# Folding W_o's last rows into the ffn matrix, an open output bank, and a reordered start and hand-over in a two-attention kernel

**Profile.** The page is one execution under the profiler, slowest core; times in us unless marked ns, Lnnn a source line. Parts: engine busy times, 40 slices in busy tenths (PEclk is TensorE's granted clock), DMA queues, the critical chain, the costliest instruction groups (busy, mean ns, idle before and its releaser), DMA issues.

```text
span 271.6 us, 6355 instructions; the slowest of 8 cores (268.6 to 271.6 us)
## 1 busy us (share of the span) xinstructions
PE 236.4 (87%) x2417; PEld 158.1 (58%) x2417; DVE 178.8 (66%) x466; ACT 133.0 (49%) x218; POOL 75.9 (28%) x100
## 2 busy tenths in 40 slices
PE   0999999999999897798496989899999999889964
PEld 0896587888677564544153545465565555556543
DVE  3531330688647979858989799779899899043124
ACT  3683120033663554844326344466575676744640
POOL 4001000000041526749938323261222221210200
PEclk9999999999999999999777799799999999999989
DMA  5999920000001928503904661000000000000011
GB/s 160 271 306 353 329 95 1 19 0 2 1 0 32 207 52 197 93 0 84 208 3 110 148 114 27 4 2 2 3 3 2 3 4 2 1 2 1 2 39 39
DMA packets 21071, 19.86 MB, mean 73 GB/s; under 512 B 7986, under 2 KB 20018, under 8 KB 20914
## 3 DMA queue, kind: packets, MB, share of 16 engines
q1 hardware_dynamic: 21042, 19.46, 28.0%
HBM read 10.37 MB, written 0.52 MB: 40 GB/s over the span
## 4 chain that ended last, share of the span: by engine, by line
PE 58%; DVE 19%; ACT 8%; issue 5%; POOL 4%; DMA 3%; SPq 1%; POOLq 0%; DVEq 0%; ACTq 0%
PE ps L884 11%; PE ps L1002 10%; PE ps L959 9%; PE ps L1018 7%; DVE pm L719 7%; PE ps L1028 5%; PE ps L866 4%; PE ps L1044 3%; PE ps L1078 3%; DVE ps L716 2%; DMA qst<-hml 2%; ACT region_p L606 2%; PE ps L938 2%; DVE region_p L692 2%; ACT hml L504 1%
## 5 line engine op out<-in xcount | busy, mean ns | idle before, releaser
L606 ACT ACTIVATE region_p<-ps 128x1024 f32<-128x1024 f32 (+3 forms) x96 | 69.2, 773 | 53.9 <-PE ps L1002 53.6
L719 DVE TENSOR_REDUCE pm<-ps 128x1 f32<-128x512 f32 x96 | 62.6, 686 | 10.7 <-PE ps L959 9.5
L959 PE MATMUL ps<-region_k,qst 96*32 96x512 bf16 (+3 forms) x640 | 49.1, 368 | 12.7 <-DMA qst<-hml 5.8
L429 POOL TENSOR_TENSOR region_p<-region_p,seen 128x128 int32<-128x128 int32 x64 | 28.6, 456 | 87.1 <-ACT region_p L606 87.1
L1002 PE MATMUL ps<-qst,region_k 98*128 98x256 bf16 (+7 forms) x384 | 40.1, 248 | 1.9 <-ACT region_p L606 1.7
L1018 PE MATMUL ps<-region_p,vu 128*17 128x256 f32 (+7 forms) x768 | 40.7, 332 | 0.5 <-ACT region_p L606 0.4
L1002 PEld LDWEIGHTS ps<-qst,region_k 98*128 98x128 bf16 x384 | 30.3, 100 | 13.4 <-ACT region_p L606 6.1
L959 PEld LDWEIGHTS ps<-region_k,qst 96*32 96x32 bf16 x640 | 14.6, 96 | 31.9 <-DVE pm L716 16.5
L716 DVE CUSTOM_DVE_ANT_0 ps<-ps,masks 128x128 f32<-128x128 f32 (+1 forms) x64 | 31.0, 495 | 3.2 <-PE ps L959 2.9
L1018 PEld LDWEIGHTS ps<-region_p,vu 128*17 128x17 f32 x768 | 20.7, 100 | 16.8 <-issue 3.2
L381 POOL TENSOR_TENSOR region_p<-region_p,region_r 128x1024 f32<-128x1024 f32 x4 | 9.4, 2358 | 68.0 <-ACT region_p L488 68.0
(11 more groups left out here) (112 smaller groups left out, 285.1 us busy)
## 6 DMA issues: line engine op xcount, KB each, us to landing
region_k<-hml SPq DMA_DIRECT2D x24, 256.0 KB, 3.5
region_r<-in_rope SPq DMA_DIRECT2D x1, 2048.0 KB, 15.4
x<-in_x SPq DMA_DIRECT2D x3, 512.0 KB, 9.3
qst<-hml SPq DMA_DIRECT2D x24, 64.0 KB, 3.1
region_k<-in_wvT_a SPq DMA_DIRECT2D x1, 1024.0 KB, 14.6
region_k<-in_wkT_a SPq DMA_DIRECT2D x1, 1024.0 KB, 15.4
region_k<-in_woT_a SPq DMA_DIRECT2D x1, 1024.0 KB, 15.8
region_k<-in_wq_a SPq DMA_DIRECT2D x1, 1024.0 KB, 17.8
```

The costliest lines, as they stand in the source:

```text
L429: pool.tensor_tensor(tile, tile, seen[:, :].unsqueeze(1).to_broadcast([P, HG, OT]), ALU.mult).then_inc(hid_ok, 1)
L606: act.activation(prob[:, s % SLOTS_P, :, off:], ps[:, bank:bank + 2, :].rearrange("p b (h t) -> p (b h) t", t=QB)[:, :, off:], ACT.Exp, sc ...
L719: dve.tensor_reduce(to, bank, AX.X, ALU.max).then_inc(mx_done, 1)
L959: last = pe.matmul(ps[h * COLS:(h + 1) * COLS, bank, 0:keys], qst[0:KROWS, u * HG + h, (j * GT + a) * OT:(j * GT + a + 1) * OT], kst[0:KRO ...
```

**Old kernel.**

| | before |
|---|---|
| time, median of 3 runs | 274.81 us |
| profiled execution's own time | 273.4 us |
| span of its slowest core | 271.6 us |
| TensorE (PE) busy | 236.4 us, 87% |
| VectorE (DVE) busy | 178.8 us, 66% |
| ScalarE (ACT) busy | 133.0 us, 49% |
| GpSimd (POOL) busy | 75.9 us, 28% |
| chain that ended last | PE 58%, DVE 19%, ACT 8%, issue 5%, POOL 4%, DMA 3% |

**Reference program.**

```
x = x + linear_attention(layernorm(x))     # 16 heads of 64: q (k^T v) W_o, no softmax
x = x + ffn(layernorm(x))                  # x W^T + (x summed over 4 groups of 64 columns) disha
x = x + causal_attention(layernorm(x))     # 16 heads of 16, rotary, biases, softmax, W_o and b_o
x = x + ffn(layernorm(x))
```

**Change tried.**

- Head: the first two tiles are normalized ahead of the other two of their group; the product with W_v goes to other banks, so that it no longer waits for the last eviction of turned tiles; the product with W_o is made of 64 x 64 quarters without the zero half of kvT, and W_q's rows are loaded in the matching order; m is made one half of its rows at a time, and the first token product starts on the first half.
- Middle: rest(1) goes from VectorE to GpSimd; sines(3) and rotated(3) of GpSimd go into the first steps of the attention; the shift of two norms is four operations on one column each; the DMAs of block 0's maxima are issued by ScalarE.
- Maxima: in the tiles on the diagonal of the first two groups the mask is added by TensorE, and VectorE takes a plain maximum; the split of the maxima into two bf16 parts is done after the turn, on 16 partitions, and no longer before it. The order of the later tiles changes.
- End: in the last block W_o's last 128 rows are turned and multiplied with weff; the ffn of the context's first half is accumulated into a bank that stays open; after the last context only the products with W_o and with the folded matrix are left, and neither waits for the other.

```diff
+        pool.wait_ge(layer_in, LAYER)
+        pool.tensor_copy(hide_q[:, :], masks[:, GTOK - P:GTOK]).then_inc(hide_ok, 1)
...
         cosines(0)
         cosines(1)
         low(0)
+        rest(1)
         low(1)
         cosines(2)
         sines(2)
         rotated(2)
+        rest(2)
         cosines(3)
-        rest(2)
-        sines(3)
         low(2)
-        rotated(3)
...
+            if s == 2:
+                sines(3)
+            if s in (4, 6):
+                rotated(3, slice(s // 2 - 2, s // 2 - 1))
+            if s == 8:
                 rest(3)
...
         turned_third(2)
         high(1)
+        keys(2)
         middle(1)
-        keys_queries(2)
+        queries(2)
         third_norm(3)
         act.activation(sd[:, CLOSE, 1:2], eps[:, :], ACT.Exp).then_inc(table_ok, 1)
         turned_third(3)
         values(2)
-        keys_queries(3)
+        keys(3)
+        queries(3)
         high(2)
-        values(3)
+        act.wait_ge(mx_done, MAX_INDEX["rows", 0] + 1)
+        for h in range(HG):
+            act.dma_start(qst[KROWS:SROWS, h, 0:QB], m_row[:, 0, h * OT:(h + 1) * OT]).then_inc(m_first, 16)
+        values(3, (0,))
+        middle(2)
+        values(3, (1,))
...
+        def scale_and_shift(ln, g, tiles=slice(0, GT)):
             e = LN[ln, g]
-            scale_of(e)
+            scale_of(e, tiles)
             dve.wait_ge(rs_ok, SCALE[ln, g] + 1)
-            dve.scalar_tensor_tensor(nb[:, e, :], mv[:, e, :, 0], -1.0, rs[:, e, :], ALU.mult, ALU.mult).then_inc(nb_ok, 1)
+            if ln == 3 and g >= 2:
+
+                for j in range(GT):
+                    last = dve.tensor_scalar(nb[:, e, j:j + 1], mv[:, e, j, 0:1], rs[:, e, j:j + 1], -1.0, ALU.mult, ALU.mult)
+                last.then_inc(nb_ok, 1)
+            else:
+                dve.scalar_tensor_tensor(nb[:, e, tiles], mv[:, e, tiles, 0], -1.0, rs[:, e, tiles], ALU.mult, ALU.mult
+                                         ).then_inc(nb_ok, 1)
...
-                    keys = (a + 1) * P
+                keys = (a + 1) * P if c == j else GTOK
+                if c == j and j >= 2:
                     dve.tensor_tensor_reduce(bank[:, 0:keys], bank[:, 0:keys], mask_q[:, GTOK - keys:], 1.0, 3 * NEG,
                                              ALU.add, ALU.max, to).then_inc(mx_done, 1)
                 else:
-                    dve.tensor_reduce(to, bank, AX.X, ALU.max).then_inc(mx_done, 1)
+                    dve.tensor_reduce(to, bank[:, 0:keys], AX.X, ALU.max).then_inc(mx_done, 1)
             elif item[0] == "rows":
-                dve.tensor_copy(m_row[:, item[1], :], bank[0:2 * JA, 0:P // 2].bitcast(BF16)).then_inc(mx_done, 1)
...
+                elif what == "wo turned":
+                    dve.tensor_copy(wo_turned, bank[:, 0:D]).then_inc(mx_done, 1)
+                elif what == "wo ffn":
+                    dve.tensor_copy(wo_ffn, bank[:, 0:D]).then_inc(mx_done, 1)
...
-            dve.tensor_reduce(nm[:, n, :], pm[:, n, :, :], AX.X, ALU.max, negate=True).then_inc(nm_ok, 1)
-            dve.wait_ge(nm_ok, 3 * n + 1)
-            dve.tensor_copy(nmb[:, n, 0, :], nm[:, n, :]).then_inc(nm_ok, 1)
-            dve.wait_ge(nm_ok, 3 * n + 2)
-            dve.tensor_tensor(nmb[:, n, 1, :], nm[:, n, :], nmb[:, n, 0, :], ALU.subtract).then_inc(nm_ok, 1)
-
+            dve.tensor_reduce(nm[:, n, :, :], pm[:, n, :, :].unsqueeze(1).to_broadcast([P, 2, JA, GROUPS]), AX.X, ALU.max,
+                              negate=True).then_inc(nm_ok, 1)
...
-        dve.wait_ge(wo_ok, 1)
         for t in range(2):
-            to = x3T[:, :, QB + t * P:QB + (t + 1) * P]
-            dve.tensor_tensor(to, ps[:, TB, :].rearrange("p (c t) -> p c t", c=KC)[:, :, t * P:(t + 1) * P], to,
-                              ALU.add).then_inc(x3_ok, 1)
-        dve.wait_ge(wo_ok, 2)
-        dve.tensor_tensor(xo[:, 2:4, :], ps[:, TB + 1, :].rearrange("p (t d) -> p t d", t=2), xo[:, 2:4, :], ALU.add).then_inc(x3_ok, 1)
-        dve.wait_ge(x3_ok, 3)
+            dve.wait_ge(wo_ok, t + 1)
+            dve.tensor_tensor(xo[:, 2 + t, :], ps[:, TB + t, t * D:(t + 1) * D], xo[:, 2 + t, :], ALU.add).then_inc(x3_ok, 1)
+        dve.wait_ge(x3_ok, 2)
         statistics(CLOSE, lambda j: xo[:, j, :], range(2, 4), CLOSE * GT + 2)
-        finish(1, lambda t: ps[:, MB + t, t * D:(t + 1) * D])
+        finish(1, lambda t: ps[:, YB, t * D:(t + 1) * D])
...
         def attend_linear(g):
-            residual("x", g, xnT1[:, :, g * GTOK:(g + 1) * GTOK], m_sb)
+            if g == 0:
+                pe.wait_ge(m_act, 1)
+                pe.matmul(ps[:, TB, 0:D], xnT1[:, 0, 0:P], m_sb[:, 0, :], start=True, stop=False)
+                pe.wait_ge(m_dve, 1)
+                pe.matmul(ps[:, TB, 0:D], xnT1[:, 1, 0:P], m_sb[:, 1, :], start=False, stop=True)
...
+                                     kst[0:KROWS, u * HG + h, c * GTOK:c * GTOK + keys], start=True, stop=(c != j or j >= 2))
+                if c == j and j < 2:
+                    for h in range(HG):
+                        last = pe.matmul(ps[h * COLS:(h + 1) * COLS, bank, a * P:keys], ident_b[:, 0:OT], hide_q[:, :],
+                                         start=False, stop=True)
             elif item[0] == "rows":
                 n = item[1]
-                pe.wait_ge(nm_ok, 3 * n + 3)
-                last = pe.transpose(ps[0:2 * JA, bank, 0:P // 2].bitcast(BF16), nmb[:, n, :, :].rearrange("p o n -> p (o n)"),
-                                    ident_b[:, :])
+                pe.wait_ge(nm_ok, n + 1)
+                last = pe.transpose(ps[0:2 * JA, bank, 0:P], nm[:, n, :, :].rearrange("p o n -> p (o n)"), ident[:, :])
...
+                elif what == "wo turned":
+                    for c in range(KC):
+                        last = pe.transpose(ps[:, bank, c * P:(c + 1) * P], wo[:, KC - 1, c * P:(c + 1) * P], ident[:, :])
+                elif what == "wo ffn":
+                    for c in range(KC):
+                        last = pe.matmul(ps[:, bank, 0:D], wo_turned[:, c * P:(c + 1) * P], weff[:, c, :],
+                                         start=(c == 0), stop=(c == KC - 1))
...
-            if n == 0:
-                pe.wait_ge(tr_sb, TR[1, GROUPS - 1] + 2)
             for c, k in ((1, 0), (1, 1), (0, 0), (0, 1)):
                 if n == 0 and c == 0:
                     pe.wait_ge(flip_sb, 1)
-                last = pe.matmul(ps[:, 2 * n + c, :], g_sb[:, k, c * P:(c + 1) * P], wvT_a[:, k, n * GTOK:(n + 1) * GTOK],
+                last = pe.matmul(ps[:, T1B[n] + c, :], g_sb[:, k, c * P:(c + 1) * P], wvT_a[:, k, n * GTOK:(n + 1) * GTOK],
...
         pe.wait_ge(wk_in, 16)
+        pe.wait_ge(tr_sb, TR[1, GROUPS - 1] + 2)
...
-            for r in range(4 * n, 4 * n + 4):
-                last = pe.matmul(ps[:, r // 2, (r % 2) * D:(r % 2 + 1) * D], kvT[:, r, :], woT_a[:, r, :], start=True, stop=True)
-                if r % 2 == 1:
-                    last.then_inc(u_ok, 1)
-        pe.wait_ge(wq_in, 16)
+            for i in (2 * n, 2 * n + 1):
+                for part, heads in enumerate(((0, 2), (3, 1))):
+                    for to, head in enumerate(heads):
+                        rows, r = slice(head % 2 * DKA, (head % 2 + 1) * DKA), 2 * i + head // 2
+                        last = pe.matmul(ps[to * DKA:(to + 1) * DKA, 2 * part + n, (i % 2) * D:(i % 2 + 1) * D],
+                                         kvT[rows, r, :], woT_a[rows, r, :], start=True, stop=True)
+                    if i % 2 == 1:
+                        last.then_inc(u_ok, 1)
+        pe.wait_ge(wq_in, 16 * 4)
         pe.wait_ge(weffc_ok, 1)
-        for r in range(PAIRS):
-            if r % 2 == 0:
-                pe.wait_ge((u_act, u_dve)[r // 2 % 2], r // 4 + 1)
-            for c in range(KC):
+        for c in range(KC):
+            for i, r in enumerate((0, 1, 4, 5, 2, 3, 6, 7)):
+                if c == 0 and i % 2 == 0:
+                    pe.wait_ge((u_act, u_dve)[i // 2 % 2], i // 4 + 1)
                 last = pe.matmul(ps[:, KB + c, 0:D], wq_a[:, r, c * P:(c + 1) * P], u_sb[:, r, :],
-                                 start=(r == 0), stop=(r == PAIRS - 1))
-        last.then_inc(m_ok, 1)
-        pe.wait_ge(m_act, 1)
-        pe.wait_ge(m_dve, 1)
+                                 start=(i == 0), stop=(i == PAIRS - 1))
+            last.then_inc(m_ok, 1)
 
         attend_linear(0)
...
+            if s == PARTIAL_STEP:
+
+                pe.wait_ge(mx_done, MAX_INDEX["wo turned", 1] + 1)
+                for t in range(2):
+                    for c in range(KC):
+                        pe.matmul(ps[:, YB, t * D:(t + 1) * D], x3T[:, c, QB + t * P:QB + (t + 1) * P], weff[:, c, :],
+                                  start=(t == 0 and c == 0), stop=False)
...
         transposes(0, 1, lambda j: vals[:, j, :], range(KC - 1, KC)).then_inc(c_tr, 1)
         pe.wait_ge(c_sb, 1)
-        for c in range(KC):
```

(98 more changed lines are left out.)

77 lines of the change are left out of this document (43 added, 34 removed).

**Outcome.** Change in run time: -3.6%.

The changed kernel takes 264.57 us (median of six runs, 263.57 to 266.45) against 274.80 us for the kernel before on the same chip: ratio 0.9638, 95% interval 0.9596 to 0.968, faster by 10.2 us. Some executions of the kernels here fall into a slower state, with a lower granted clock on the cores of a die (of before one took 300.37 us, and with the mask on VectorE again two of four took 296 us and more); they are left out of every ratio. The profiled execution of after spans 262.7 us, that of before 271.6 us.

The account below looks back on a forecast made before the run. TensorE, 87% busy, was taken to bound the kernel. Head 3, hand-over 4 and end 1.8, less 1 for folding and 1 for the mask, gave 6.8 us, some 8 with the clock: 266.5 us, range 262.5 to 271.0.

Parts of the forecast that it names:

- the side: Whole kernel: faster by over 0.5%, chance 0.88; within 0.5% 0.06, slower 0.06.
- The head: Before the attention: W_v waits less, W_o drops its zero half, first pair and m start earlier; 3 us, all on the chain.
- The hand-over to the attention: Start of the attention: VectorE's small operations no longer stretch beside GpSimd; 5 us, counted as 4 us.
- TensorE's stall: At the hand-over: TensorE idled 3.58 us behind a VectorE subtraction stretched to 2.80 us; the change removes that subtraction.
- four short operations in place of a stretched one: At the hand-over: the stretched shift of 2.10 us becomes four short operations, some 1.4 us less.
- GpSimd's moved work: Steps 2 to 6: sines(3) and rotated(3) may hold up some hidings, so 4 us counted instead of 5.
- The clock: A little less throttling of TensorE in the hand-over's stretch lifts the gain from 6.8 to some 8 us.
- Takes this operation away and moves the addition: At the hand-over: the change removes VectorE's 8-column subtraction and moves GpSimd's 2.87 us addition; part of the 4 us.
- The mask's matmuls: Mask matmuls added on TensorE: estimated to cost 1 us on the chain.
- The end: After the last context: the new order adds W_o's sum right behind its first matmuls; some 1.8 us gained.
- about 2 us of TensorE work, half hidden: Last block's steps: turning and folding add about 2 us of TensorE work, half hidden, counted as 1 us lost.

**Why the prediction was right on the side, and short on the size.**

The main cause of the 10.2 us is that VectorE no longer splits the row maxima of the scores by operations from SBUF to SBUF, which waited for GpSimd while TensorE stood and then ran at a lower clock. With that split put back alone, and all the rest of the change kept, the kernel takes 275.23 us, as long as before (274.63 us); the changed kernel takes 264.57 us. With GpSimd's order put back alone it takes 265.80 us, and no other part that was put back alone adds more than some 2 us. The 10.7 us of that first run are not the price that the split had before: there its operations for the first block of the attention also meet GpSimd and last 2.60 and 2.26 us, where before both took 0.17 us while GpSimd idled.

- **The head, forecast at 3 us, was right where it ends, and did not come through whole.** The lead is 2.9 us at the first turn behind the matrix m (53.39 to 50.48 us): 0.8 us is there when the product with W_v begins, and the product with W_o in quarters falls from 3.72 to 1.96 us in the timelines. The Trainium skill, TensorEngine Tiling (Array Packing), The Solution, has the 128x128 array reconfigured into 4 independent tiles of 64x64. This trace agrees: 16 quarters took 1.96 us, 0.12 us each, and 8 whole products had taken 3.72 us, 0.47 us each. The forecast put all of the lead on the chain; at step 2 of the attention's 96 steps 0.4 us of it is left on the slowest cores (1.6 us by the medians of the 8 cores), and the head was not undone by itself.
- **The hand-over to the attention, forecast at 4 us from VectorE's stretched operations, was right in its mechanism, and in its size by luck in part.** The 4 us were made of 3.6 us for TensorE's stall, 1.4 us for four short operations in place of a stretched one, and 1 us off for GpSimd's moved work. The stall alone gave 3.75 us: before, step 4's exponential came 7.34 us behind step 2's, and after, 3.59 us. The short operations are 1.5 us shorter (0.58 for 2.10 us), but as the lead shrank up to step 2, their gain is not seen; so it is in part luck that the sum of the three is near 3.75.
- **The clock, forecast at 1.2 us, and the order of the maxima's tiles, which the forecast left out, are where the sum fell short.** Between step 4 and step 80 the lead grows by another 6.2 us: 1.9 us up to step 16, 2.1 us up to step 32, 2.2 us up to step 80. TensorE's clock fell in and after the stall (means of 0.58, 0.57 and 0.52 in the stretches 132 to 136, 136 to 140 and 146 to 152 us), while it is 1.00 there now. On the slowest core a second stall of 2.21 us stood in the trace before, behind a subtraction of 2.50 us beside a GpSimd operation of 2.61 us, and the forecast counted only the first; on the other seven cores that subtraction took 0.17 us. The order of the later tiles is worth 2.4 to 3.2 us of the steps up to 80, since with the old order alone they take that much longer on each of the 8 cores; 1.2 us of it lies in steps 32 to 80. How the rest divides was not settled.
- **"Takes this operation away and moves the addition": the first half did most of it.** By the times the new order of GpSimd is worth 1.2 us, the operations taken away 10.7 us (275.23 less 264.57). The prices do not add up to the gain: with GpSimd's order put back alone, steps 0 to 32 take 2.6 to 3.8 us longer, with the split put back alone 4.5 to 8.2 us, and before they took 5.5 to 6.9 us longer than now.
- **The mask's matmuls, forecast to cost 1 us, were misjudged in sign.** With the mask on VectorE again the kernel takes about 2 us more (ratio 0.9725 against 0.9638). VectorE is spared a readout of 0.14 us for each of 32 tiles, but the trace does not show VectorE as the limit there: the loss lies in steps 0 to 16, with VectorE less busy (20.0 to 23.2 of 25 us on the 8 cores, for 23.3 to 24.0) and TensorE's mean granted clock at 0.77 to 0.93 in 125 to 150 us, where it is 1.00 with the mask on TensorE; steps 16 to 80 take the same time in both. Why the clock falls there without these matmuls was not tested.
- **The end, forecast at 1.8 us gained, gains 2.1 us; "about 2 us of TensorE work, half hidden" was the step that failed.** The fold and the open bank put 3.5 us of TensorE work into the last block, since the half of the ffn in the open bank (1.96 us) was not counted, and that block takes 3.0 us longer. Net it loses 0.9 us, where 0.8 us was counted as gained. With the fold undone the stretch from the last block's first scores to the end takes 32.5 to 32.9 us on the 8 cores in place of 33.8 to 34.2, and the kernel 263.00 us. The stretch that the work was added to had no room for it: before, from 10 to 20 us behind that block's first scores, TensorE was busy for 9.81 of 10 us. Part of the 0.9 us is the clock: the last two products run at a mean of 0.57, and on a core where they ran at 1.00 the same end took 33.2 us.

The sum came out at 8.3 us against 10.2. Up to step 80 it had counted 7.2 us (head, hand-over, mask and clock), and the lead there is 10.3 us; at the end the fold's loss took 1.7 us of that back. The two misses have opposite signs, so it is in part luck that the sum came so near.

The waits agree with the Trainium skill, SBUF — State Buffer, Who interferes with whom. By it a VectorE instruction with two SBUF inputs contends with a GpSimd instruction that reads SBUF, as does a copy or cast in a mode that uses both ports, and one with at most one SBUF input outside those modes does not. Here the subtraction with two SBUF inputs took 2.80 us beside an addition of 2.87 us, and the operation with one SBUF and one PSUM input took 0.34 us beside an addition of 1.54 us.

**What to carry to other kernels.**

A VectorE operation of 0.17 us can last as long as the GpSimd operation beside it (2.80 beside 2.87 us here), so on the path to TensorE try small operations fed from PSUM, or made of single columns, while GpSimd works; here both kinds were spared the wait. A stall of TensorE can cost more than its length (the clock behind one of 3.58 us was 0.57 over 4 us): look at the granted clock behind it before sizing what its removal gives. Where executions scatter by more than the effect, compare the length of a stretch on all cores: that showed the order of the tiles, which the times did not. Before work is taken from the end and put beside a stage, look at how much its engine stands there: with TensorE busy for 9.81 of 10 us, added matmuls cost nearly their full time (3.0 of 3.5 us here).

**What the runs showed of the hardware that was not expected.**

- Four VectorE operations on one column each (128x1, float32, the scale from SBUF) took 0.58 us inside a GpSimd operation of 2.61 us, where one operation of 128x4 with two SBUF inputs took 2.10 us. The cast of 128x8 from float32 to bf16, with one SBUF input, waited (2.60 us beside 2.60 us), and the cast of 16x128 from PSUM did not (0.28 us).
- After a stall of 5.30 us the mean granted clock was 0.73 over the next 8 us, with TensorE busy for 7.81 us of them.
- With the same work and the same end, the granted clock of the last two products differed from core to core of one execution: with the mask on VectorE its mean was 1.00 on core 0, 0.67 on core 1 and 0.50 on core 6, and the two took 1.13 and 1.03, 1.15 and 1.89, and 2.08 and 1.91 us.
